# Raw tables in the place of their low parts, float32 lookups in block 0, and a new order of TensorE's work around the grams and layer 3

**Profiler page.** One profiled execution on the slowest core, in us unless ns is written; L12 is line 12 of the kernel. 1 busy time (PEld: TensorE's weight loads), 2 busy tenths in 40 slices (PEclk: granted clock), 3 DMA queues, 4 the chain that ended last, 5 costly groups with the idle time before them and its releaser, 6 DMA issues.

```text
span 381.9 us, 10226 instructions
## 1 busy us (share of the span) xinstructions
PE 336.3 (88%) x4249; PEld 325.1 (85%) x4249; DVE 254.9 (67%) x790; ACT 143.8 (38%) x235; POOL 252.7 (66%) x265
## 2 busy tenths in 40 slices
PE   0676557999999989999999999998999999998957
PEld 0675557998999979998899889997999899998947
DVE  3989872897379736995579737974599557952001
ACT  2455425332443334333433344423533353252321
POOL 5777777777777777777777777777777776500200
PEclk9989896999999999999999999999999999999968
DMA  8988632651346132633255234543264235405410
GB/s 206 263 233 227 175 84 63 123 144 48 106 98 168 54 102 63 144 117 73 81 119 148 55 100 87 120 116 96 62 134 129 58 98 95 110 15 119 98 29 1
DMA packets 45228, 41.64 MB, mean 109 GB/s; under 512 B 31616, under 2 KB 37042, under 8 KB 45184
## 3 DMA queue, kind: packets, MB, share of 16 engines
q1 hardware_dynamic: 36010, 23.93, 25.8%
q0 software_dynamic: 8368, 16.94, 17.2%
q10 hardware_dynamic: 806, 0.14, 0.2%
HBM read 35.33 MB, written 5.65 MB: 107 GB/s over the span
## 4 chain that ended last, share of the span: by engine, by line
PE 71%; DVE 10%; POOL 8%; issue 3%; ACT 3%; DMA 3%; ACTq 0%
PE ps_o L351 31%; PE ps_m L389 16%; PE ps_g L377 14%; POOL rows L327 7%; DVE onehot L720 7%; PE ps_t L360 5%; PE ps_m L416 2%; DVE h_lo L748 2%; ACT h L607 2%; DMA rows<-tables,idx 1%; PE ps_o L452 1%; DVE h_hi L746 1%; ACT h L600 1%; PE ps_t L438 1%; DMA last_scratch<-inter 1%
## 5 line engine op out<-in xcount | busy, mean ns | idle before, releaser
L327 POOL DMA_INDIRECT rows<-tables,idx x256 | 249.3, 974 | 81.9 <-issue 76.2
L720 DVE TENSOR_SCALAR onehot<-oh_ids,rownum 125x256 fp32r<-125x256 int16 x640 | 197.5, 383 | 25.1 <-PE ps_o L351 25.1
L351 PE MATMUL ps_o<-onehot,tbl_hi 125*128 125x256 f32 x640 | 164.5, 295 | 15.1 <-DVE onehot L720 14.8
L351 PE MATMUL ps_o<-onehot,tbl_lo 125*128 125x256 f32 x640 | 158.5, 286 | 0.0
L351 PEld LDWEIGHTS ps_o<-onehot,tbl_hi 125*128 125x128 f32 x640 | 124.5, 194 | 18.7 <-issue 9.9
L351 PEld LDWEIGHTS ps_o<-onehot,tbl_lo 125*128 125x128 f32 x640 | 124.8, 195 | 0.0
L563 ACT ACTIVATE emb<-ps_o 128x512 f32<-128x512 f32 x40 | 32.8, 820 | 113.3 <-PE ps_o L351 113.3
L377 PE MATMUL ps_g<-emb 128*54 128x54 f32 x2048 | 57.6, 219 | 6.7 <-ACT inter L592 5.0
L377 PEld LDWEIGHTS ps_g<-emb 128*54 128x54 f32 x2048 | 56.0, 134 | 7.7 <-ACT inter L592 5.2
L580 ACT ACTIVATE emb<-ps_t 128x512 f32<-128x512 f32 x64 | 49.9, 798 | 17.5 <-PE ps_t L360 17.5
L360 PE MATMUL ps_t<-ident,rows 128*128 128x128 f32 x256 | 38.7, 279 | 12.5 <-DMA rows<-tables,idx 12.3
(11 more groups left out here) (62 smaller groups left out, 217.4 us busy)
## 6 DMA issues: line engine op xcount, KB each, us to landing
oh_ids<-onehot_ids SPq DMA_DIRECT2D x16, 320.0 KB, 4.0
rows<-tables,idx POOLq DMA_INDIRECT x256
interaction_scratch<-inter SPq DMA_DIRECT2D x28, 91.0 KB
x<-interaction_scratch SPq DMA_DIRECT2D x21, 117.0 KB
inter<-small_tables SPq DMA_DIRECT2D x4, 448.0 KB
x<-small_tables SPq DMA_DIRECT2D x3, 448.0 KB
h<-small_tables SPq DMA_DIRECT2D x3, 448.0 KB
interaction_scratch<-inter SPq DMA_DIRECT2D x28, 42.2 KB
```

Source lines behind the costliest of these rows:

```text
L327: pool.indirect_dma_start(rows[:, G % RING, k, :], None, tables[field], bass.IndirectOffsetOnAxis(ap=idx[:, 4 * G + k:4 * G + k + 1], axis=0),
L351: mm = pe.matmul(o, tbl[p][:, k, PCH * q + c, :], onehot[:, part % PARTS, c, :], start=(q + c + p == 0), stop=(q == 1 and c == PCH - 1 and ...
L720: op = nc.vector.tensor_scalar(onehot[:, part % PARTS, c, :], ids, rownum[0:TPART, PCH * q + c:PCH * q + c + 1], None, ALU.is_equal)
```

**Starting point.**

- median of 3 runs: 380.99 us (380.94 to 381.66)
- the profiled execution: its own time, and the span of its trace: 384.26 us, 381.9 us
- TensorE matmul, busy: 336.3 us (88%)
- VectorE, busy: 254.9 us (67%)
- GpSimd, busy: 252.7 us (66%)
- ScalarE, busy: 143.8 us (38%)
- TensorE's waits for gathered rows, all told: 12.3 us
- last gather issued: 330.74 us

**Reference program.**

```python
e = jnp.stack([tbl_0[ids[:, 0]], ..., tbl_25[ids[:, 25]]], axis=1)        # 2048 x 26 x 128
combined = jnp.concatenate([dense[:, None, :], e], axis=1)                # 27 features
inter = jnp.einsum('bfd,bgd->bfg', combined, combined)[:, iu, ju]         # pairs above the diagonal
h = jnp.concatenate([dense, inter, dense], axis=1)                        # 607 columns
h = jnp.maximum(h @ W_top1 + b_top1, 0.0)                                 # 512
h = jnp.maximum(h @ W_top2 + b_top2, 0.0)                                 # 256
y = h @ W_top3                                                            # 1
```

**Patch.** The raw tables, the raw weights of the pairs and of layer 2 are loaded straight to where their low parts will be (the same bytes under two names), without the four staging buffers; only the dense weights of layer 1 still pass through `x`. Block 0 looks up in the raw tables in float32; ScalarE makes the high parts as before, VectorE overwrites a raw table with its low part once block 0's lookup has used it, and the parts of the weights are made after block 0's grams are copied. Lookups 0 and 1 of block 1 stand ahead of the grams of block 0. From block 2 on, layer 3 stands one block later, between the first transposes; one-hot 9 stands ahead of the split of `h1`. In the last block the order of grams, transposes and layer 1 is another, layer 3 follows the grams, and VectorE has the relus of the first half in ScalarE's place. The diff without its semaphores and its helpers for addresses:

```diff
         emb = sb("emb", [128, EW])
-        tbl = [sb(f"tbl_{p}", [TPART, NO, TCHUNKS, DIM], f32r) for p in ("hi", "lo")]
+        tbl_hi = sb("tbl_hi", [TPART, NO, TCHUNKS, DIM], f32r)
+        w1_hi = sb("w1_hi", [128, XCHUNKS, N1], f32r)
+        w2_hi = sb("w2_hi", [128, K1, N2], f32r)
+
+        with (nc.sbuf_tensor("tbl_raw", [TPART, NO, TCHUNKS, DIM], f32) as tbl_raw,
+              nc.sbuf_tensor("w1_raw", [128, XCHUNKS, N1], f32) as w1_raw,
+              nc.sbuf_tensor("w2_raw", [128, K1, N2], f32) as w2_raw):
+            pass
+        tbl = [tbl_hi, sb("tbl_lo", [TPART, NO, TCHUNKS, DIM], f32r)]
+        w1r = [w1_hi, sb("w1_lo", [128, XCHUNKS, N1], f32r)]
+        w2r = [w2_hi, sb("w2_lo", [128, K1, N2], f32r)]
...
-        inter_flat = inter[:, :, :, :].rearrange("p a g t -> p (a g t)")
-        stage = [x[:, :, :].rearrange("p c b -> p (c b)"), h1[:, :, :].rearrange("p c b -> p (c b)"),
-                 inter_flat[:, 0:1024], inter_flat[:, 1024:2048]]
-        NS = len(stage)
+        dense_weights = x[:, :, :].rearrange("p c b -> p (c b)")
...
-            def load_stage(n):
-                src, r, w = items[n]
-                wait(sp, stage_split, n - NS + 1)
+            def load_raw(n):
+                src, r = raw_of(n)
+                home = dense_weights if n == DENSE_ITEM else homes_of(n)[2]
                 for p0, p1 in ((0, 112), (112, r)):
-                    sp.dma_start(stage[n % NS][p0:p1, 0:w], src[p0:p1, :]
-                                 ).then_inc(stage_loaded[n % NS], 16)
+                    sp.dma_start(home[p0:p1, :], src[p0:p1, :]).then_inc(raw_loaded[n], 16)
...
             sp.dma_start(idx[:, :], gather_ids).then_inc(idx_loaded, 16)
-            load_stage(0)
             sp.dma_start(rownum[:, :], row_numbers).then_inc(rownum_loaded, 16)
             load_oh_ids(0, 0)
-            load_stage(1)
+            load_raw(0)
             sp.dma_start(ident[:, :], identity).then_inc(ident_loaded, 16)
-            load_stage(2)
-            load_stage(3)
+            load_raw(1)
+            load_raw(2)
             load_dense(0)
+            load_raw(3)
             load_oh_ids(0, 1)
+            for n in range(4, NO):
+                load_raw(n)
+            for n in (DENSE_ITEM, NO, W2_ITEM):
+                load_raw(n)
             for dst, src in ((w3s, w3), (b1s, b1), (b2s, b2)):
                 sp.dma_start(dst[:, :], src).then_inc(w3_biases_loaded, 16)
-            for n in range(NS, 9):
-                load_stage(n)
             next_oh_ids(0, 0)
             next_dense(0)
-            for n in range(9, ITEMS):
-                load_stage(n)
             next_oh_ids(0, 1)
...
             def lookup(i, k):
                 u = k // 2
                 if i == 0:
-                    pe.wait_ge(stage_split, k + 1)
+                    pe.wait_ge(raw_loaded[k], 32)
+                if i == 1:
+                    pe.wait_ge(low_made[k], 1)
                 if k % 2 == 0:
                     wait(pe, onehot_placed, UNITS * i + u - 1)
                 b = (UNITS * i + u) % 2
@@ -347,7 +355,11 @@
                     part = 2 * (NO * i + k) + q
                     pe.wait_ge(onehot_ready, part + 1)
                     for c in range(PCH):
-                        for p in range(2):
+                        if i == 0:
+                            mm = pe.matmul(o, tbl_raw[:, k, PCH * q + c, :],
+                                           onehot[:, part % PARTS, c, :].bitcast(f32),
+                                           start=(q + c == 0), stop=(q == 1 and c == PCH - 1))
+                        for p in range(2 if i else 0):
                             mm = pe.matmul(o, tbl[p][:, k, PCH * q + c, :], onehot[:, part % PARTS, c, :],
                                            start=(q + c + p == 0), stop=(q == 1 and c == PCH - 1 and p == 1))
...
             def layer2(m):
+                if m == 0:
+                    pe.wait_ge(low_made[W2_ITEM], 1)
...
             lookup(0, 7)
+            lookup(0, 8)
             transposes(0, 6)
-            lookup(0, 8)
+            lookup(0, 9)
+            lookup(1, 0)
             transposes(0, 7)
-            lookup(0, 9)
+            lookup(1, 1)
             pe.wait_ge(grams_cleared, 2)
             grams(0, range(BANKS))
             pe.wait_ge(w3_biases_loaded, 16 * 3)
             for i in range(1, LAST):
-                lookup(i, 0)
-                lookup(i, 1)
+                if i > 1:
+                    lookup(i, 0)
+                    lookup(i, 1)
                 transposes(i, 0)
+                if i > 1:
+                    layer3(i - 2)
                 transposes(i, 1)
                 lookup(i, 2)
                 lookup(i, 3)
@@ -506,13 +526,13 @@
                 transposes(i, 6)
                 layer2(i - 1)
                 transposes(i, 7)
-                layer3(i - 1)
                 grams(i, range(BANKS))
 
             i = LAST
             lookup(i, 0)
             lookup(i, 1)
             transposes(i, 0)
+            layer3(i - 2)
             transposes(i, 1)
             lookup(i, 2)
             lookup(i, 3)
@@ -522,35 +542,35 @@
             transposes(i, 3)
             for k in range(6, NO):
                 lookup(i, k)
+            grams(i, range(BANKS // 2))
             transposes(i, 4)
-            grams(i, range(BANKS // 2))
+            layer1(i - 1, range(K1))
             transposes(i, 5)
-            layer1(i - 1, range(K1))
             transposes(i, 6)
             layer2(i - 1)
             transposes(i, 7)
+            grams(i, range(BANKS // 2, BANKS))
             layer3(i - 1)
-            grams(i, range(BANKS // 2, BANKS))
             last_layer1(0)
             last_layer2(0)
             last_layer3(0)
-            pe.wait_ge(y_copied, LAST)
+            last_layer1(1, XORDER[:1])
             pe.wait_ge(gram_copied, BANKS * BLOCKS)
             pe.transpose(y_turn, ycol[:, :], ident[:, :]).then_inc(y_turned, 1)
-            last_layer1(1)
+            last_layer1(1, XORDER[1:])
             last_layer2(1)
             last_layer3(1)
...
+            make_high(0)
+            make_high(1)
             place_rows(0, 0)
+            make_high(2)
             place_onehot(0, 0)
-            split_hi(3)
             place_rows(0, 1)
-            split_hi(4)
+            make_high(3)
             place_rows(0, 2)
-            split_hi(5)
+            make_high(4)
             place_onehot(0, 1)
-            split_hi(6)
+            make_high(5)
             place_rows(0, 3)
-            split_hi(7)
             place_onehot(0, 2)
             place_rows(0, 4)
-            split_hi(8)
+            make_high(6)
             place_rows(0, 5)
-            split_hi(9)
+            make_high(7)
             place_onehot(0, 3)
+            make_high(8)
+            make_high(9)
             place_rows(0, 6)
-            split_hi(10)
+            place_onehot(0, 4)
             place_rows(0, 7)
-            split_hi(11)
-            place_onehot(0, 4)
-            split_hi(12)
-            split_hi(13)
             copy_grams(0, range(BANKS))
+            for n in (DENSE_ITEM, NO, W2_ITEM):
+                make_high(n)
...
             place_onehot(i, 4)
+            copy_grams(i, range(BANKS // 2))
             place_rows(i, 4)
-            copy_grams(i, range(BANKS // 2))
+            relu1(i - 1, 0)
             place_rows(i, 5)
-            relu1(i - 1, 0)
             relu1(i - 1, 1)
             place_rows(i, 6)
+            place_rows(i, 7)
             relu2(i - 1)
-            place_rows(i, 7)
             copy_grams(i, range(BANKS // 2, BANKS))
             act.wait_ge(gram_copied, BANKS * BLOCKS)
             store_last(act, 1, [(1, s) for s in range(QUADS)])
             load_last_x(act, 1, 1)
-            act.wait_ge(h1_split, K1 * LAST)
-            act.wait_ge(l3_done, LAST)
-            last_relu(0)
-            act.wait_ge(last_l3_done, 1)
-            nc.scalar.activation(ylast[:, 0:HALF], last_l3(0), ACT.Copy).then_inc(ylast_ready, 1)
-            last_relu(1)
+            last_relu()
...
+            def make_low(n):
+                high, low, raw = homes_of(n)
+                if n < NO:
+                    dve.wait_ge(onehot_used, 2 * (n + 1))
+                dve.wait_ge(high_made[n], 1)
+                nc.vector.tensor_tensor(low, raw, high.bitcast(f32), ALU.subtract
+                                        ).then_inc(low_made[n], 1)
+
+            def add_dense_weights():
+                dve.wait_ge(raw_loaded[DENSE_ITEM], 32)
+                nc.vector.tensor_tensor(dense_weights[:, 0:N1], dense_weights[:, 0:N1],
+                                        dense_weights[:, N1:2 * N1], ALU.add).then_inc(w1_dense_added, 1)
...
+            make_onehot(0, 0)
+            make_onehot(0, 1)
+            place_dense(0)
+            for k in range(2, NO):
                 make_onehot(0, k)
-                if k == 1:
-                    place_dense(0)
```

(118 more changed lines are left out.)

**Effect.** Run time went up by 1.1%.

The changed kernel took 384.34 us (median of 4 runs, 384.04 to 387.3), the kernel before 381.33 us beside it (4 runs): ratio 1.011, 95% interval 1.0065 to 1.0155. It is slower by 3 us, or 1.1%, where 376.5 us was predicted. The profiled execution took 384.10 us with a span of 382.3 us.

What follows compares the result with a forecast made beforehand. TensorE bounds the kernel from the end of block 0 on, sharing block 0 with VectorE and the gathers. Opening -1.5, middle +4, end -1.3 + 0.8 + 2: sum 4, so 376.5 us; range 371.5 to 382, faster 0.80.

Steps and rivals of the forecast that it cites:

- the opening: Block 0 to layer 1: grams 0 done at about 64.5 us, layer 1 at about 86, 1.5 us lost.
- strongest way to slower: Float32 lookups catch more half clock, VectorE behind by another 6 us into block 1: 384 us; slower in all 0.13.
- layer 3's move: Middle blocks: layer 3's time returns between transposes, VectorE waits; net gain 1.7 us in block 1, 0.45 in each next five.
- One-hot 9 ahead of the split of `h1`: Blocks 1 to 6: lookup 9 no longer waits for its one-hot (1.21 us), 1.4 us gained in each.
- The gain forecast for block 1: Block 1: layer 3 no longer stands ahead of the grams; net 1.7 us gained.
- The last block: Last block: VectorE falls behind, 1.3 us lost.
- The tail: Last half: relus free of ScalarE's DMA issues gain 0.8 us; fewer gaps may win back half of 4 us of half clock.

**Why the prediction missed.**

The prediction was 376.5 us, faster; the kernel took 384.34 against 381.33 before. It put a fair value on the parts that win and on the opening, and missed what VectorE's wait does. Its terms add up to 4 us, which from 380.99 gives 377.0 and not 376.5. Its strongest way to slower gave 384 us, about what was measured, but that is a coincidence: it had the float32 lookups catch more half clock and VectorE 6 us late in block 1. Layer 1 of block 0 began where the forecast had it, and the time was lost in the blocks behind.

**The main cause.** Layer 3 was moved from behind the last transposes of a block to between the first transposes of the next, and VectorE's copy of its result to behind one-hot 2. That copy then waits for layer 3 (1.5 to 1.8 us a block), and one-hots 3 to 7, which TensorE's lookups and layer 1 need, are queued behind it. With the copy put behind one-hot 7 and nothing else altered the kernel took 376.86 us (4.1 below before); with layer 3 and its copy put back in the old place, 374.99 us (6.6 below before). As changed it is 3.0 above. So of the move's 9.6 us about 7 are VectorE's wait and about 2.5 layer 3's own place, by these medians. The traces agree: blocks 2 to 6 took 41.9 to 42.4 us as changed, 40.6 with the copy late and 40.2 with layer 3 back, against 41.7 before, which is 1.4 and 0.4 us a block, or 7 and 2 us.

**The step that failed.** It is the price of layer 3's move with VectorE's wait for it. The prediction won 1.4 us a block by one-hot 9 and wrote a net gain of 0.45 us in each of blocks 2 to 6, so that the move cost 0.95. It named the wait but gave it no price: from 1.7 us in block 1, where nothing of this stands yet, to 0.45 in the others is 1.25 us for layer 3's own time and the wait together, and with layer 3 read as 1.05 us that leaves 0.2 for the wait. The runs show 1.8 us for the move, of which the wait is 1.4. VectorE has next to no slack there: in block 3 of the changed kernel it works from 154.9 us to 170.5 without a gap, it makes each half of a one-hot in 1.25 us (40 instructions in 12.48) where TensorE uses one up in 0.96, and of the wait of 1.76 us 1.4 reach the end of layer 1 (25.9 us after the block's start, 24.5 with the copy late). The 9.7 us for which VectorE stands idle just before, until TensorE frees a one-hot buffer, come too early to help, and its busy share of 67% tells nothing of this stretch. The five blocks lost 0.3 us each where 0.45 was to be won: 3.7 us of the miss. Most of the rest is the last block (2.3 us) and the tail (0.8).

**One-hot 9 ahead of the split of `h1`.** Predicted 1.4 us in each of six blocks. Alone in the kernel before it gave 374.76 us against 381.58, with blocks of 40.2 us in place of 41.7. The mechanism and its size held, 1.5 us a block; it is most of what the change had to give, and more than offset. The gain forecast for block 1, where layer 3 falls away ahead of the grams, was 1.7 us and came to 2.0.

**The opening.** Predicted: grams of block 0 done at 64.5 us, VectorE then late with the low parts of the weights, layer 1 at 86. Measured: 63.3 and 85.84 us. The float32 lookups, 3.46 us each in place of 1.94, cost 15.2 us and are paid by the time that TensorE had waited for gathered rows (12.3 us before, 2.1 after) and by its wait of 5.0 us for ScalarE ahead of the grams of block 0, which is gone. The half clock that the prediction feared from them did not come: the granted clock from 50 to 66 us was 0.79 before, where TensorE had stood idle for those 5.0 us, and 1.00 after, and all 256 instructions of these grams took 6.70 us where the last 192 had taken 7.61. The Trainium skill, in "FP8 and Floating Point Precision", section "TensorE Precision Notes", has true float32 take four passes through the array; the traces here give 0.43 us for a float32 product of 256 columns against 0.12 for a float32r one, 3.6 times. That layer 1 began within 0.2 us of the forecast is in part luck. The forecast went over VectorE, and its terms (64.5, 5 and 15) add up to 84.5; the chain of waits goes over TensorE from 70.13 us on, and 2.9 us of it are the half clock of its first two lookups, 6.73 us in place of 3.83. The two lookups taken ahead of the grams gave TensorE a head start that it lost in a wait of 5.8 us for one-hot 2 of block 1: with two one-hots made ahead of the low parts, in time that VectorE had spent waiting, the kernel took 379.33 us, about 5 less than as changed.

**The last block.** Predicted 1.3 us lost, for VectorE falling behind; measured about 3.6, from its first lookup (1.1 us late) to the end of its grams (4.7 us late). That term was mis-sized, and a second cost was in no term. Layer 3 ahead of the lookups and VectorE's wait for it cost 1.9 us there. With the copy late only 0.5 of it came back. A likely reason is that TensorE then reached the block 7 us sooner and VectorE made more of its one-hots beside gathers, at 0.31 us for an instruction in place of 0.26: with layer 3 back in its old place these lookups still took 22.3 us, and with one-hot 9 moved alone 22.4, against 21.2 before. And a second relu of layer 1 stood behind a copy of turned rows, which itself stood behind layer 1: layer 2 began 2.98 us after layer 1 in place of 2.00, and ran at half clock for most of its 4.58 us. With that relu first these were 2.0 and 3.14 us, and the kernel took 383.46 us, no more than 1 us less, which is within the spread of the runs.

**The tail.** Predicted 2.8 us won, measured 2.0 against a second trace of the kernel before and 4.4 against the first, which was an execution 3.3 us over its median. With the relus of the first half on VectorE, layer 2 of that half (eight float32 products) took 2.17 us at full clock; before, 3.65 and 3.80 us at half clock, after TensorE had been idle for 3.0 and 3.2 us behind ScalarE's DMA issues. The Trainium skill says in "TensorE: Matmul & The Clock Gate", "What's actually happening", that the throttled state is the default one and that activity releases it; two traces of the old order agree, with a granted clock of 0.50 behind that idle time, and the trace of one-hot 9 moved alone does not show it: there TensorE was idle for 3.1 us at the same place and ran the products in 2.17 us at a granted clock of 1.00. In the new order, where TensorE waits 0.4 us there, all five traces have 2.17 us. So this term held in kind, and its size differs from one execution to another.

The parts, by medians against the kernel before: one-hot 9 alone -6.8; all but the move of layer 3 -6.6, so that the opening, the last block and the tail come to about nothing together; the move, taken as the difference, +9.6; in all +3.0. The intervals of the first two reach from -3.0 to -7.6 and from -4.1 to -9.0 us, so that what the opening, the last block and the tail are worth together is known only to a few us.

What stays open is why the granted clock fell at layer 2 of the last block behind the gap of 2.98 us in three traces and not in a fourth with the same gap, and why it did not fall in one of three behind the idle 3 us of the old tail. The traces tie VectorE's slower pace to single gathers, but no run tried what in a gather holds it up.

**What to carry to other kernels.**

A 0.16 us instruction is priced by what it waits for and by what is queued behind it on its own engine. Before moving such a copy, compute when its input is ready at its new place, and how long the engine behind it is without slack: here 1.4 us of a wait of 1.5 to 1.8 went through to the block's time, because VectorE makes a one-hot half in 1.25 us and TensorE uses it in 0.96. Put a small copy that nobody is in a hurry for behind the work that the critical engine is about to need, and judge each part of a composite change alone: one of these parts won about 7 us and another lost nearly 10.

**What the hardware showed that was not expected.**

VectorE's one-hot instructions (125 x 256, int16 to float32r) followed each other after 0.31 us in the mean while GpSimd issued gathers and after 0.26 us once it had stopped, in one and the same trace. The difference is not spread evenly: about every fourth instruction, the one that starts 0.5 to 0.6 us after the start of a gather, took 0.54 us in place of 0.34. The half clock in the layers of the last block of the kernel before varies between executions: until about 375 us in one trace and about 370 us in another, of spans 381.9 and 379.8 us, and not at all in a trace of the same program with one one-hot moved, behind 3.1 us without work in the same place. And the granted clock can fall after work has begun again: in the last block of the changed kernel TensorE was idle for 2.1 us, began layer 2 at 354.90 at a granted clock of 1.00, and had 0.50 from 357 to 359 us.
